# Decoder layer with top-2 experts: router on whole tokens, down weights crossed earlier, fewer router operations

### What does this kernel compute?

```python
x = layernorm(x + attention(x))                    # 16 heads; q, k, v rounded to fp8 with one scale each
x = layernorm(x + graph_attention(ctx_512, x))     # sim = QK of ctx; keep the 76 largest of a row's 256
                                                   # A = sigmoid(sim) * kept; (A + A.T) / 2; times gamma
# feed-forward
scores = x @ gate_w.T                              # 8 experts
ew, ei = top_k(scores, 2); ew = softmax(ew)
comb   = sum over a of ew[a] * onehot(ei[a])
routed = sum over e of comb[e] * (silu(x @ w_gate[e].T) * (x @ w_up[e].T)) @ w_down[e].T
shared = silu(x @ sh_gate.T) * (x @ sh_up.T) @ sh_down.T
out    = layernorm(x + routed + sigmoid(x @ se_gate_w.T) * shared)
```

### Which lines change?

The router's scores are taken from the whole f32 tokens in every batch; from batch 2 on the high half is copied from that copy and the low half is the difference of the two in SBUF, and the experts' first product waits for it. The down weights are crossed and copied inside batch 0's score loop. Three matmuls of ones are issued in the prologue while PE waits for a copy. A prologue copy goes from DVE to ACT. The router's DVE work reads PSUM directly and makes both one-hots in one operation. In batch 0 two rounds of the search stand ahead of the router where one stood behind it. At the end the order of the last second products changes, and in batch 2 one crossing of the attention moves behind the up product.

```diff
@@ down weights
+            (PE, batch 0's scores)  if h % 2 == 1:
+                    weights_across(NWG + (h - AHEAD) // 2)
-                        weights_across(NWG)          (PE, batch 1's scores, h = 3, 7, 11, 15)
...
-            exponentials(0, 6, 12)
+            exponentials(0, 6, 8)
+            weights_out(NWG)
+            exponentials(0, 8, 10)
+            weights_out(NWG + 1)
+            exponentials(0, 10, 12)
+            weights_out(NWG + 2)
             attended(0, 0)
-            exponentials(0, 12, NH)
+            exponentials(0, 12, 14)
+            weights_out(NWG + 3)
+            exponentials(0, 14, NH)
+            weights_out(NWG + 4)
@@ halves, ACT and DVE
-                if b < SPLIT:
-                    release(act.copy(x2T[:, b % 2, :, :], src), ("x2t", b))
-                else:
-                    act.copy(x2high[:, :, :], src).then_inc(xhigh_done, 1)
+                release(act.copy(x2T[:, b % 2, :, :], src), ("x2t", b))
+                if b >= SPLIT:
+                    read_out(act, ("x2t", b))
+                    if b > SPLIT:
+                        full(act, ("u", b - 1, NP2 - 1))
+                    act.copy(x2high[:, :, :], x2T[:, b % 2, :, :]).then_inc(xhigh_done, 1)
...
-                release(dve.tensor_tensor(x2low[:, :, :], src[:, :].rearrange("p (k s) -> p k s", k=KC),
-                                          x2high[:, :, :].bitcast(F32), ALU.subtract), ("x2t", b))
+                dve.tensor_tensor(x2low[:, :, :], x2T[:, b % 2, :, :], x2high[:, :, :].bitcast(F32),
+                                  ALU.subtract).then_inc(xlow_done, 1)
@@ experts_in and route, PE
+                if b >= SPLIT and f == 0 and name == "g":
+                    pe.wait_ge(xlow_done, b - SPLIT + 1)
...
-                parts = [x2T[:, b % 2]] if b < SPLIT else [x2high[:].bitcast(F32), x2low[:].bitcast(F32)]
-                        for n, part in enumerate(parts):
-                            ins = pe.matmul(dst[:, t * 16:t * 16 + NW], part[:, k, t * P:(t + 1) * P], gwT[:, k, :], ...
+                        ins = pe.matmul(dst[:, t * 16:t * 16 + NW], x2T[:, b % 2, k, t * P:(t + 1) * P], gwT[:, k, :], ...
@@ router, DVE
-                release(dve.tensor_copy(rsc[:, :, :], src[:, :, 0:NW]), ("rt", b))
...
-                for t in range(QT):
-                    for j in range(2):
-                        w = rw[:, t, 0:1] if j == 0 else rw2[:, t, 0:1]
-                        n = step(dve.tensor_scalar(hot[:, t, j, :], iota[:, :], ridf[:, t, j:j + 1], w, ALU.is_equal, ALU.mult))
+                return step(dve.tensor_tensor(hot[:, :, :, :], iota..., ridf..., ALU.is_equal))
...
+                n = step(dve.tensor_scalar(comb[:, :, NE:NE + 3], rtanh[:, :, :], 0.5, 0.5, ALU.mult, ALU.add))
+                n = step(dve.tensor_tensor(hot[:, :, :, :], hot[:, :, :, :], comb[:, :, NE + 1:NE + 3]..., ALU.mult))
@@ rounds of the search, DVE
-                cuts = (0, 2, 4) if b == 0 else (0, 3, 5) if second else (0, 4, 6)
+                cuts = (0, 2, 5) if b == 0 else (0, 3, 5) if second else (0, 4, 6)
                 if before:
                     experts_out(b - 1, 0)
+                else:
+                    topk_rounds(b + 1, cuts[1] + 1, cuts[2])
                 found = router_scores(b)
                 router_weights(b, found)
...
-                if nxt:
+                if before and nxt:
                     topk_rounds(b + 1, cuts[1] + 1, cuts[2])
@@ prologue
             x_across(2)
+            x_across(3)                (ACT)
-            x_across(3)                (DVE)
             context_across(0)
+            keep_running(3, "MU")      (PE)
@@ end, PE
-            for f in range(NP2 - LAG, NP2):
-                for t in range(QT):
-                    experts_out(B - 1, t, 2 * f, 2 * f + 2)
+            for t, f in ((0, NP2 - 3), (0, NP2 - 2), (1, NP2 - 3), (0, NP2 - 1), (1, NP2 - 2), (1, NP2 - 1)):
+                experts_out(B - 1, t, 2 * f, 2 * f + 2)
```

More of the change, by code:

```diff
@@ L160, in decoder_layer @@
         x2T = sb("x2T", [P, 2, KC, S])
-        rsc = sb("rsc", [P, QT, NW])
         rtop = sb("rtop", [P, QT, 8])
@@ L164, in decoder_layer @@
         ridf = sb("ridf", [P, QT, 2])
[L165 to L168, removed]
+        rarg = sb("rarg", [P, QT, 3])
+        rtanh = sb("rtanh", [P, QT, 3])
         hot = sb("hot", [P, QT, 2, NE])
-        comb = sb("comb", [P, QT, NW])
+        comb = sb("comb", [P, QT, NW + 2])
         combT = sb("combT", [NW, S])
@@ L237, in decoder_layer @@
                 plan((name, b, 0) if name == "avt" else (name, b), "AV1")
-        plan(("gw",), "MG")
         for n in range(NWG, NWT):
-            plan(("wt", n), ("MU", "MG")[n % 2])
+            plan(("wt", n), ("MG", "MU")[n % 2])
+        plan(("gw",), "MU")
         for b in range(B):
@@ L303, in decoder_layer @@
         whigh_done, wlow_done, xhigh_done = sem("weights_high_done"), sem("weights_low_done"), sem("x2_high_done")
+        xlow_done = sem("x2_low_done")
         rarg_done, rtanh_done, comb_done = sem("router_arg_done"), sem("router_tanh_done"), sem("comb_done")
@@ L651, in _ @@
             x_across(2)
+            x_across(3)
             act.wait_ge(ld_small, 32)
@@ L701, in _ @@
                     release(act.copy(gwT[:, :, :], src[:, 0:KC * 16].rearrange("p (k n) -> p k n", k=KC)[:, :, 0:NW]), ("gw",))
-                    weights_out(NWG)
                 if nxt:
@@ L710, in _ @@
                     weigh_sim(b + 1)
-                if b == 0:
-                    weights_out(NWG + 1)
                 if nxt:
@@ L715, in _ @@
                     attended(b + 1, 0)
-                if b == 0:
-                    weights_out(NWG + 2)
-                if nxt:
                     exponentials(b + 1, 12, NH)
-                if b == 0:
-                    weights_out(NWG + 3)
-                    weights_out(NWG + 4)
                 src = full(act, ("x2t", b))
                 src = src[:, :].rearrange("p (k s) -> p k s", k=KC)
-                if b < SPLIT:
-                    release(act.copy(x2T[:, b % 2, :, :], src), ("x2t", b))
-                else:
-                    act.copy(x2high[:, :, :], src).then_inc(xhigh_done, 1)
-                act.wait_ge(rarg_done, 2 * (b + 1))
+                if b >= 2:
+                    full(act, ("u", b - 2, NP2 - 1))
+                release(act.copy(x2T[:, b % 2, :, :], src), ("x2t", b))
[4 more added lines that the diff above has]
+                    act.copy(x2high[:, :, :], x2T[:, b % 2, :, :]).then_inc(xhigh_done, 1)
+                act.wait_ge(rarg_done, 3 * (b + 1))
                 act.activation(rtanh[:, :, :], rarg[:, :, :], ACT.Tanh, scale=0.5).then_inc(rtanh_done, 1)
@@ L915, in x2_low @@
             def x2_low(b):
-                src = full(dve, ("x2t", b))
                 dve.wait_ge(xhigh_done, b - SPLIT + 1)
-                release(dve.tensor_tensor(x2low[:, :, :], src[:, :].rearrange("p (k s) -> p k s", k=KC),
-                                          x2high[:, :, :].bitcast(F32), ALU.subtract), ("x2t", b))
+                dve.tensor_tensor(x2low[:, :, :], x2T[:, b % 2, :, :], x2high[:, :, :].bitcast(F32),
+                                  ALU.subtract).then_inc(xlow_done, 1)
             def hidden(b, f):
@@ L945, in router_scores @@
                 src = full(dve, ("rt", b))[:, 0:QT * 16].rearrange("p (t n) -> p t n", t=QT)
-                release(dve.tensor_copy(rsc[:, :, :], src[:, :, 0:NW]), ("rt", b))
+                for t in range(QT):
+                    n = step(dve.max(rtop[:, t, :], src[:, t, 0:NE]))
+                dve.tensor_copy(rarg[:, :, 0], src[:, :, NE]).then_inc(rarg_done, 1)
+                after(n)
+                for j in range(2):
+                    dve.tensor_tensor(rarg[:, :, j + 1], rtop[:, :, j], rtop[:, :, 1 - j], ALU.subtract).then_inc(rarg_done, 1)
@@ L947, in router_scores @@
+                for t in range(QT):
+                    ins = dve.max_index(ridx[:, t, :], rtop[:, t, :], src[:, t, 0:NE])
+                release(ins, ("rt", b))
                 read_out(dve, ("rt", b))
-                for t in range(QT):
-                    n = step(dve.max(rtop[:, t, :], rsc[:, t, 0:NE]))
-                dve.tensor_copy(rarg[:, :, 1], rsc[:, :, NE]).then_inc(rarg_done, 1)
+                n = step(dve.tensor_copy(ridf[:, :, :], ridx[:, :, 0:2]))
                 after(n)
-                dve.tensor_tensor(rarg[:, :, 0], rtop[:, :, 0], rtop[:, :, 1], ALU.subtract).then_inc(rarg_done, 1)
@@ L953, in router_scores @@
-                for t in range(QT):
-                    n = step(dve.max_index(ridx[:, t, :], rtop[:, t, :], rsc[:, t, 0:NE]))
-                after(n)
-                return step(dve.tensor_copy(ridf[:, :, :], ridx[:, :, 0:2]))
+                return step(dve.tensor_tensor(hot[:, :, :, :], iota[:, :].unsqueeze(1).unsqueeze(1).broadcast_to((P, QT, 2, NE)),
```

(36 more changed lines are left out.)

### What did one profiled run look like?

The page is one execution under the profiler, slowest core; times in us unless marked ns, Lnnn a source line. Parts: engine busy times, 40 slices in busy tenths (PEclk is TensorE's granted clock), DMA queues, the critical chain, the costliest instruction groups (busy, mean ns, idle before and its releaser), DMA issues.

```text
span 249.7 us, 4091 instructions
## 1 busy us (share of the span) xinstructions
PE 221.0 (88%) x1383; PEld 158.7 (64%) x1383; DVE 195.3 (78%) x591; ACT 118.4 (47%) x210; POOL 94.0 (38%) x99
## 2 busy tenths in 40 slices
PE   7899987898778699898899998988988999899990
PEld 2554765643345377676656686856566999799980
DVE  5299689999799679999997999999956788562114
ACT  2443555898698740126963656456814320013100
POOL 8400047375067122522722523249651065121621
PEclk9999999999999999999999999999997999999998
DMA  5799000000000105000010060000000700007001
GB/s 146 251 358 276 14 13 13 17 3 0 0 3 17 29 4 190 0 0 0 7 40 6 3 210 21 3 1 0 3 0 1 211 24 0 3 1 231 3 0 42
DMA packets 12206, 13.38 MB, mean 54 GB/s; under 512 B 2445, under 2 KB 11418, under 8 KB 11674
## 3 DMA queue, kind: packets, MB, share of 16 engines
q1 hardware_dynamic: 12186, 13.13, 17.2%
HBM read 11.18 MB, written 1.09 MB: 49 GB/s over the span
## 4 chain that ended last, share of the span: by engine, by line
PE 63%; DVE 23%; ACT 6%; issue 6%; POOL 1%; POOLq 0%; DVEq 0%; ACTq 0%
PE MU L1259 11%; PE MG L1259 10%; DVE negm L849 6%; PE AV L1218 4%; PE SA L1184 3%; PE MU L1272 3%; PE SA L1272 3%; DVE work L788 3%; ACT wgu_expo_silu L608 3%; DVE top L783 3%; PE MG L1272 3%; PE ST L1203 3%; PE AV L1098 3%; PE AV L1289 2%; PE MG L1133 2%
## 5 line engine op out<-in xcount | busy, mean ns | idle before, releaser
L608 ACT ACTIVATE wgu_expo_silu<-ST,cexp 128x512 f32<-128x512 f32 x64 | 39.9, 684 | 10.8 <-PE ST L1203 10.7
L469 POOL TENSOR_TENSOR wd_hid<-hid,cb 128x512 f32<-128x512 f32 x20 | 25.2, 1276 | 47.4 <-DVE hid L928 26.8
L849 DVE TENSOR_REDUCE negm<-SA 128x2 f32<-128x512 f32 x64 | 40.9, 682 | 1.9 <-PE SA L1184 1.5
L636 ACT ACTIVATE wgu_expo_silu<-MG 128x512 f32<-128x512 f32 x20 | 11.9, 597 | 50.3 <-PE MG L1259 50.2
L416 POOL TENSOR_TENSOR qs<-qs,qm 128x512 f32<-128x512 f32 x11 | 14.2, 1291 | 55.8 <-DVE qm L830 55.8
L1203 PE MATMUL ST<-qx,kmask 128*128 128x256 bf16 x128 | 22.8, 275 | 8.4 <-ACT wgu_expo_silu L608 6.6
L1184 PE MATMUL SA<-kmask,qx 128*128 128x512 bf16 x64 | 22.5, 383 | 5.1 <-DVE negm L849 4.8
L783 DVE MAX8 top<-work 128x8 f32<-128x256 f32 x72 | 26.7, 412 | 0.0
L446 POOL TENSOR_TENSOR rstd<-vare,halfneg 128x2 f32<-128x2 f32 (+1 forms) x16 | 10.2, 638 | 43.7 <-DVE vare L873 43.7
L928 DVE TENSOR_TENSOR hid<-MU,wgu_expo_silu 128x512 f32<-128x512 f32 x20 | 13.8, 689 | 15.7 <-PE MU L1259 15.6
L788 DVE MATCH_REPLACE8 work<-top,work 128x256 f32<-128x256 f32 x64 | 25.7, 408 | 0.0
(11 more groups left out here) (208 smaller groups left out, 491.8 us busy)
## 6 DMA issues: line engine op xcount, KB each, us to landing
cb<-comb_dram SPq DMA_DIRECT2D x4, 1152.0 KB, 5.9
x_sb<-in_x_dram SPq DMA_DIRECT2D x2, 512.0 KB, 5.0
wgu_expo_silu<-in_L_ffn_w_gate_dram SPq DMA_DIRECT2D x1, 1024.0 KB, 8.3
wgu_expo_silu<-in_L_ffn_w_up_dram SPq DMA_DIRECT2D x1, 1024.0 KB, 7.6
wd_hid<-in_L_ffn_w_down_dram SPq DMA_DIRECT2D x2, 512.0 KB, 6.0
out_dram<-yo SPq DMA_DIRECT2D x8, 128.0 KB, 1.8
wqkv_avT_attn<-in_L_attn_W_qkv_dram SPq DMA_DIRECT2D x1, 512.0 KB, 5.4
kmask<-k SPq DMA_DIRECT2D x32, 16.0 KB, 1.8
```

Of the source, the lines that this page charges most:

```text
L469: pool.tensor_tensor(hid[:, 2 * f:2 * f + 2, :], hid1[:, n % RING, :, :], weight, ALU.mult).then_inc(hid_done, 1)
L608: release(act.activation(expo[:, h % ER, :, :], src[:, :].rearrange("p (t s) -> p t s", t=QT), ACT.Exp, scale=cexp[:, 0:1]), ("st", b, h))
L849: release(dve.tensor_reduce(negm[:, t, h:h + 2], src[:, :].rearrange("p (h s) -> p h s", h=2), AX.X, ALU.max, negate=True), ("s", b, i))
```

### How fast was the old version?

| | before |
|---|---|
| time, median of 3 | 251.94 us (251.48 to 252.86) |
| profiled execution | 251.54 us, span 249.7 us |
| PE busy | 221.0 us, 88% |
| DVE busy | 195.3 us, 78% |
| ACT busy | 118.4 us, 47% |
| POOL busy | 94.0 us, 38% |
| chain of waits, by engine | PE 63%, DVE 23%, ACT 6%, issue 6%, POOL 1% |
| PE waits for ACT `wgu_expo_silu` (exponentials, L1203) | 6.6 us in 13 waits |
| PE waits for DVE `negm` (row maxima, L1184) | 4.8 us in 12 waits |
| PE waits for DVE `x2low` (L1289) | 1.4 us in 2 waits |
| granted TensorE clock, mean | 0.99 |

### What was predicted before the run?

The prediction took the chain of waits as the bound, with a different limit in each of four stretches. Terms 3.3 + 2.2 + 1.0 + 0.9 - 0.5 = 6.9 us, 6.0 taken off, gave 246.0 us, range 243.2 to 249.0.

### Did it help?

The kernel now needs 2.4% less time.

The changed kernel takes 246.64 us (median of 10), the kernel before 252.04 us (median of 10): a ratio of 0.9756, 95% interval 0.9715 to 0.9796. The ratio leaves out executions more than 1.5% above the fastest of the same kernel (here 247.81 and 247.90 us), so it lies under that of the two medians. The changed kernel's time goes with the mean granted clock of TensorE: 244.1 us at 0.995, 245.0 us at 0.990, 246.7 us at 0.988, 247.7 us at 0.982; the slowest execution took 247.9 us.

What follows compares the result with a forecast made beforehand.

Steps and rivals of the forecast that it cites:

- Batches 2 and 3: Router scores on PE: start right after one copy with half the passes, 1.66 us per batch, 3.3 us in all.
- The step on PE: Router scores no longer wait 0.70 us for the low half; passes save about 0.96 us; 1.66 us per batch.
- Shorter router on DVE: Fewer router operations on DVE, estimated to gain 0.5 us in each of batches 0 and 1.
- Moved rounds: Two search rounds of 1.44 us fit DVE's 3.42 us idle before batch 0's router: 2.9 us, 2.2 counted.
- Down weights: Batch 1's score loop gains about 0.9 us, batch 0's loses 1.4 us to five ACT copies: 0.5 us net loss.
- End: Last second products: first tile's sum complete four passes earlier, so its norm starts 0.87 us sooner.
- Ones in the prologue: The matmuls of ones in the prologue, counted as nothing.
- the sum of 6.9: Total gain of the forecast's terms over the whole kernel: 3.3 + 2.2 + 1.0 + 0.9 - 0.5 = 6.9 us.
- The 0.9 us taken off the sum beforehand: Allowance for new waits over the whole kernel: of 6.9 us summed, only 6.0 taken as gain.
- The way to the other side: Batch 0's loop stretches by all 2.9 us of copies, DVE limits up to batch 2: about 253.5 us; slower 0.05.

### Why was the prediction right, and where its terms were not?

The forecast was 246.0 us, 6.0 under the 251.9 of then; the kernel takes 246.64, 5.4 us under 252.04. The main cause, which the forecast named as its largest term, is the router on whole tokens. That part alone in the kernel before took 247.91 us against 251.99 (3.3 us of it in the two stretches that it changes), and the changed kernel with that part undone took 250.94 us. The terms one by one, as the profiled executions show them:

- **Batches 2 and 3, forecast 3.3 us: 4.1 us.** The step on PE held: scores that start 0.70 us sooner and take half the passes were to bring 1.66 us, and from the tokens' crossing to the end of the scores batch 2 went from 4.07 to 2.39 us, 1.68 less. Two things were missing. In batch 2 the granted clock had fallen behind the router (0.51 from 187 to 190 us), which stretched the experts' second products of the batch before from 1.40 to 1.74 us, one attention group from 1.04 to 1.87 and a gate product (the experts' first) from 1.41 to 1.99, 1.75 us in all; with the short router it stays at 1.00. Of this 0.5 us is lost again, as PE then waits for the router's weights, which ACT copies out (1.1 us, 0.8 before); the whole stretch gained 2.93 us. In batch 3, where the clock had been full, it gained 1.14 us, less than 1.66, for the most part since PE then waits for the router's weights (0.4 us): DVE makes the low half ahead of the router's operations, so that the half, off PE's path as forecast, delays these weights.
- **Shorter router on DVE, forecast 0.5 us in each of batches 0 and 1: 0.6 us in batch 1, and about 0.8 us in batch 3, where none was forecast.** In batch 1 the stretch behind the tokens' crossing went from 19.04 to 18.45 us. No run takes this part alone, but with whole tokens alone the stretch is 19.05 us and with the rounds put back 18.51, so it is neither of these. In batch 3 it is part of the 1.14 us above: with whole tokens alone PE waited 1.1 us for the weights there and the stretch became 0.32 us shorter; with the shorter router beside it, 1.14 us.
- **Moved rounds, forecast 2.2 us: 0.4 us, and at most about 1.1 us at the full clock.** This is the step that failed: that DVE time taken off the chain comes back nearly whole. With the rounds put back, batch 2's row maxima, the end of batch 0's stretch, stood at the same time (105.07 against 105.06 us), since the gate product on PE, stretched by the fallen clock, was the limit there, and batch 1's tokens came 0.4 us later. Without the stretched product (waits of PE filled with matmuls of ones) batch 0's router and experts took 17.09 us against 17.75 before: 0.66 us for rounds and shorter router together. The idle 3.42 us of DVE were filled as forecast; the filling was worth little because PE was next.
- **Down weights, forecast a loss of 0.5 us: a loss of about 1.3 us, by another way.** The two loops were mis-sized but harmless: +0.64 us in batch 0's (1.4 forecast), -0.95 us in batch 1's (0.9 forecast), 0.3 us gained. But PE, with less to do, then waits 1.27 us in front of batch 0's tokens, and the clock falls behind it: one attention group takes 1.33 instead of 1.00 us, the first gate product 3.24 instead of 1.92. With the weights back in batch 1's loop this wait is gone, the clock stays full and the kernel takes 245.28 us; with the weights moved and the waits filled with matmuls of ones it takes 244.55 us. The second of these shows the cause, since everything else stands in its place. The fall is in the profiled execution of each of the four kernels that have the weights moved and the waits unfilled, and in none of the four others.
- **End, forecast 0.87 us: 0.86 us**, 28 passes to 24. **Ones in the prologue, forecast nothing: 0.1 us or less**, by the trace without them.

So the total came near in part by luck. The terms measured give 0.8 us more than forecast from batches 2 and 3, about 1.5 us less from the rounds and the shorter router of batches 0 and 1 together (1.65 us instead of 3.2), and 0.8 us more lost on the weights: 5.2 us instead of the sum of 6.9. The 0.9 us taken off the sum beforehand, for new waits that no row priced, made up for half of that. (The two profiled spans differ by 4.7 us and not by 5.2, for the 0.5 us by which their prologues differ; the kernel with the router on halves has the same prologue without this loss.)

The forecast left out the clock altogether. It gave 1.25 us in batch 2, beside the passes and the wait, and took about 1.65 us in batch 0. Its falls go with a wide spread of the changed kernel's executions, from 244.1 to 247.9 us: with the waits filled they lie between 244.26 and 245.08. So filling the waits is worth 2.1 us at the median and nothing against the fastest execution. Where the slowest executions (247.4 to 247.9 us at 0.982) lose a microsecond more than the profiled one no trace shows.

The Trainium skill, page "TensorE: Matmul & The Clock Gate", Part 1, says that the array's clock passes half or all of its pulses by how busy TensorE has lately been. The traces agree on the levels (0.50 from 90 to 92 us in the changed kernel, 1.00 from 93 us on) and on the cause (filled waits, full clock).

The way to the other side, that batch 0's loop stretches by the whole 2.9 us of copies, did not come: it stretched by 0.64 us.

### What carries over to other kernels?

Time taken off an engine is worth what the next engine leaves: moving 2.9 us of DVE work into idle time brought 0.4 us, with TensorE next and slowed by its clock. Where TensorE is near the limit, look at the granted clock of each stretch before and after: work taken out in front of a wait can bring the clock down in the products behind it, and a few matmuls of no use in that wait give it back (1.7 us of span here). A serial chain on the limiting engine, such as the router's two halves, is sized well from its rows (1.66 us forecast, 1.68 in batch 2), and is worth its full length only until the next wait: 1.14 us in batch 3.

### What did the runs show of the hardware?

- Waits of TensorE of 1.27 and 0.77 us, with 0.7 us of transposes and 1.0 us of narrow passes around them, were followed by a granted clock of 0.66 over 4 us; with the same passes and the waits filled it was 1.00. I had not expected waits this short to do it. A wait of 1.24 us for exponentials 3 us ahead of the tokens, with one of 0.77 us behind them, left it at 1.00 in the kernel with the weights back.
- Operations of 128 x 8 elements on DVE took the same time from PSUM as from SBUF: the two-largest search 0.24 us for two in both, the index search 0.16 and 0.17 us.
- The one-hot of all 32 columns in one operation took 0.19 us and its multiply 0.19 us, where four operations of 8 columns that did both took 0.87 us.
